# Expert tiles of 128 token slots instead of 256, index copies on VectorE, the gather issued two steps ahead

## The chip, the cores and the metric

One core of one Trainium2 chip. The metric is the device time of one execution in microseconds (us): the median of several runs, lower is better.

## The reference, cut to what matters

For 32 batches of 112 tokens with 256 features: layer norm, cross attention of 16 heads over 375 context rows, a residual sum, and then a mixture of experts on the normed tokens `h`:

```python
logits = flat @ router_w.T + router_b            # 3584 tokens, 8 experts
topk_vals, topk_idx = jax.lax.top_k(logits, 2)
topk_w = softmax(topk_vals)
for e in range(8):
    cw = sum(where(topk_idx == e, topk_w, 0))
    y = gelu(flat @ w1[e].T + b1[e])             # 256 -> 1024
    y = y @ w2[e].T + b2[e]                      # 1024 -> 256
    out = out + y * cw
return layernorm(out + h) * ln_w + ln_b
```

So 2 x 3584 = 7168 pairs of token and expert have to go through the two layers of their expert.

## The kernel before

Four stages follow each other, with a barrier of all engines between two.

**Attention** (0 to 705 us of the profiled execution) works batch by batch and writes the normed tokens to a DRAM tensor `rows`. It leaves the router's logits in SBUF. The diff does not touch its work.

**Routing** (`route_block`, 705 to 751 us) gives each pair a slot. The slots of an expert are contiguous and start at a multiple of the tile size `TS`; `NT` tiles of `TS` slots hold any distribution of the pairs. It makes three tables: `tile_expert` (the expert number of each tile), `take` (for each slot the row of `rows` to read; 128 slots a column, `NB` columns) and `put` (the row of a DRAM tensor `y` to write). With `TS` 256 there are 35 tiles and 70 columns.

**Experts** (`expert_block`, 751 to 1188 us) goes through the tiles in a software pipeline. `expert_steps` (L1086) calls the `step` of an engine for i = -1 to NT: the first four and the last few steps are written out, and those between are a loop with two steps in its body (`Fori`, L1091). In step i:

- TensorE (PE) first loads the expert numbers of tiles i and i-1 into registers (L1218, L1220). It transposes the gathered rows `xr` of tile i+1 into PSUM bank `tb` (L1210), in 128x128 blocks of float32. Then it goes over 8 chunks f of the 1024 hidden features. For each it computes `hb` of tile i, 2 halves of three matmuls, since both operands are split in a high and a low float16 part (L1242 to L1244: weights stationary, `TS` token columns moving). After it, for the same f, it adds to `yb` of tile i-1 (L1256 to L1258: 128 tokens stationary, 256 output columns moving; once for each 128 tokens, so twice with `TS` 256). The weights are addressed by a register, so in front of each trio of L1242 to L1244 stands a register instruction, and another within it.
- ScalarE computes the gelu of `hb` into `g` (L1280), two chunks a bank.
- VectorE splits `tb` into `xt`, high (L1297) and low (L1299), for tile i+1; splits `g` into `hh` (L1306) and `hl` (L1308), 4 times a step; and at the end scales `yb` of tile i-1 and adds the bias into `ys` (L1318).
- GpSimd (POOL) copies the indices of tile i+2 into `take_now` (L1162) and issues its gather, one indirect DMA for each 128 rows (L1166). Then it waits for `ys` of tile i-1, copies indices into `put_now` (L1174) and issues the scatter (L1178), again one for each 128 rows. In 32 of the steps it adds `ln_b` to a batch of `X` (L1192), which the last stage needs.

In the listings below, `ISA` on PE is the FUSED_REGOPS of the trace, and `REGISTER_ALU` its ALU_OP.

**Combine** (1188 to 1260 us) reads the two results of each token, weights them, sums, normalises and writes the output.

PE's inner part of a step:

```python
for a in range(HALVES):
    MM(out, w1h[:, e1, a, cols], xt[:, u, a, :], start=(a == 0), stop=False)
    MM(out, w1h[:, e1, a, cols], xt[:, u, HALVES + a, :], start=False, stop=False)
    last = MM(out, w1l[:, e1, a, cols], xt[:, u, a, :], start=False, stop=(a == HALVES - 1))
```

Of the kernel before, what the change touches and what calls it, by code (L numbers as in the profile page):

```python
# [31 lines left out]
P = 128  # L32
# [22 lines left out]
TS = 256  # L55
NT = (2 * B * S + E * (TS - 1)) // TS
NB = NT * TS // P
WIDTHS = (S, E, P, B, NB, NT * E)
# [22 lines left out]
def attention_block(nc, sems, ctx, t, keep_all, rows, w2_halves):  # L81
# [171 lines left out]
    def _(sp):  # L253
# [14 lines left out]
        sp.dma_start(keep_all["fixed"][:], t["fixed"]).then_inc(loaded["fixed"], 16)  # L268
# [610 lines left out]
def route_block(nc, sems, ctx, t, keep, rows, w2_halves):  # L879
# [9 lines left out]
    before32, falling, counting, value, spare, tile_start = (  # L889
        fixed[:, sum(WIDTHS[:k]):sum(WIDTHS[:k + 1])] for k in range(len(WIDTHS)))  # L890
    before32, falling, counting, value = before32[0:S], falling[0:S], counting[0:S], value[0:S]
    tile_start = tile_start[0:1].rearrange("p (n e) -> p n e", e=E)
# [10 lines left out]
    whole2 = sb("whole2", [S, E], I32)  # L903
    past_n = sb("past_n", [1, NT, 1], F32)
# [18 lines left out]
    w2_in, ones_set = sem("w2_in"), sem("ones_set")  # L923
# [8 lines left out]
    def _(sp):  # L932
        for n, name in enumerate(("w2h", "w2l")):
# [44 lines left out]
    def _(dve):  # L978
# [67 lines left out]
        tick(V.tensor_tensor(tile_start, tile_start, ends[0:1, :].unsqueeze(1).to_broadcast([1, NT, E]), ALU.is_ge))  # L1046
        tick(V.tensor_reduce(past_n[:], tile_start, AX.X, ALU.add))
# [35 lines left out]
def expert_steps(eng, step):  # L1083

    def edge(i):  # L1086
        step(i, i % 2, 0 <= i < NT, 1 <= i, i + 1 < NT, i + 2 < NT)
    for i in (-1, 0, 1, 2):
        edge(i)
    pairs = (NT - 5) // 2  # L1090
    with eng.Fori(0, pairs) as j:  # L1091
        for u in range(2):
            step(j * 2 + (3 + u), 1 - u, True, True, True, True)
    for i in range(3 + 2 * pairs, NT + 1):
        edge(i)

def expert_block(nc, sems, ctx, t, keep, rows, y):
# [6 lines left out]
    SUB = TS // P  # L1105
# [5 lines left out]
    xr = sb("xr", [P, 2, SUB, D], F32)  # L1111
# [5 lines left out]
    ys = sb("ys", [P, 2, SUB, D], F32)  # L1117
    take_now = sb("take_now", [P, 2, SUB], U32)
    put_now = sb("put_now", [P, 2, SUB], U32)

    tb = ps("tb", [P, HALVES * TS], F32)
    hb = [ps(f"hb{k}", [P, 512], F32) for k in range(2)]
    yb = [[ps(f"yb{u}{s}", [P, 512], F32) for s in range(SUB)] for u in range(2)]

# [3 lines left out]
    FP = FC // 2  # L1128
# [6 lines left out]
    take_first, take_set, put_set = sem("take_first"), sem("take_set"), sem("put_set")  # L1135
# [3 lines left out]
    def by_parity(b, u):  # L1139

        return (b - u) * 8 * SUB + 16 * SUB

    def blocks(index, i):
        return index[:, i * SUB:(i + 1) * SUB] if isinstance(i, int) else index[:, bass.ds(i * SUB, SUB)]
# [9 lines left out]
    def _(pool):  # L1154
        def gather(i, u):

            if isinstance(i, int) and i < 2:
                nc.gpsimd.tensor_copy(take_now[:, u, :], blocks(take, i)).then_inc(take_first, 1)
                pool.wait_ge(take_first, i + 1)
            else:  # L1160
                pool.wait_ge(turned, i - 1)
                nc.gpsimd.tensor_copy(take_now[:, u, :], blocks(take, i)).then_inc(take_set, 1)  # L1162
                pool.wait_ge(loaded, 48)
                pool.wait_ge(take_set, i - 1)
            for s in range(SUB):
                nc.gpsimd.indirect_dma_start(xr[:, u, s, :], None, rows,  # L1166
                                             bass.IndirectOffsetOnAxis(ap=take_now[:, u, s:s + 1], axis=0)).then_inc(rows_in[u], 16)
# [17 lines left out]
        def step(i, u, first, second, turn, load):  # L1185
            if load and (not isinstance(i, int) or i >= 0):
                gather(i + 2, u)
            if second:
                scatter(i - 1, 1 - u)
            if not isinstance(i, int) or 3 <= i < B + 3:  # L1190

                nc.gpsimd.tensor_tensor(X[:, i - 3, :], X[:, i - 3, :], ln_b[:], ALU.add).then_inc(biased, 1)  # L1192
# [3 lines left out]
        for u in range(2):  # L1196
            pool.wait_ge(y_stored[u], 16 * SUB * ((NT + 1 - u) // 2))

    @block.tensor
    def _(pe):  # L1200
# [13 lines left out]
        def step(i, u, first, second, turn, load):  # L1214
# [12 lines left out]
            for f in range(FC):  # L1227
                if f == 2 and turn and first and not at_once:
                    transpose(i, w)
                if first:  # L1230

                    n = f // 2
                    bank = hb[n % 2]
                    if f % 2 == 0:
                        if n >= 2:
                            pe.wait_ge(h_gelu[n - 2], i + 1)
                        else:
# [406 lines left out]
```

## Time and profile before

| | us |
|---|---|
| median of 3 runs | 1260.0 |
| lowest and highest run | 1259.72, 1263.72 |
| span of the profiled execution | 1260.2 |

| engine | busy us | share of the span |
|---|---|---|
| PE matmul | 1063.0 | 84% |
| PE weight load | 771.6 | 61% |
| VectorE (DVE) | 845.7 | 67% |
| ScalarE (ACT) | 577.7 | 46% |
| GpSimd (POOL) | 440.5 | 35% |

The span is the time from the first to the last instruction of that one execution. Matmuls are pipelined: one of 256 columns is recorded with 273 ns, but the next starts 109 ns after it, so the starts tell the pace and the busy share does not.
### The profile page before, as it was taken

Reading aid. Unit: us, or ns where it says so; the run is one execution under the profiler, and the core shown is the slowest. Engines: PE = TensorE matmul, PEld = TensorE weight load, DVE = VectorE, ACT = ScalarE, POOL = GpSimd, SP = SyncE. Lnnn points to the kernel's source line nnn. Section 1 sums busy time; section 2 is a strip of 40 time slices with the busy share of each in tenths; the row PEclk is TensorE's granted clock in tenths of the full one; section 3 lists DMA queues with packets and bytes.
Section 4 is the critical chain, followed back from the end, with each engine's and each line's share of the span. In section 5 each row is a group of like instructions: output and inputs, shape, how many; then the busy total and the mean of one; then the engine's idle time right before and its main releaser. Section 6 shows DMA issues by size and latency. Waiting matters only on the chain. (4 is left out here: it accounts for less than half of the span.)

```text
span 1260.2 us, 32311 instructions
## 1 busy us (share of the span) xinstructions
PE 1063.0 (84%) x10438; PEld 771.6 (61%) x10439; DVE 845.7 (67%) x2431; ACT 577.7 (46%) x1243; POOL 440.5 (35%) x497
## 2 busy tenths in 40 slices
PE   2599999999999999999999118999999999899471
PEld 1355556566666656666665117888888888778451
DVE  5676877777777777777775775555555556545278
ACT  3356666666666666666666002222222222222143
POOL 2232323232232323323230152444444444442355
PEclk9699999999999999999999558999999999999786
DMA  9645555555555655655542611111111111111395
GB/s 228 149 128 149 152 152 161 137 164 161 153 168 148 166 141 170 164 156 164 160 131 63 250 61 46 45 48 42 42 50 42 45 46 43 49 39 28 86 262 149
DMA packets 131791, 149.34 MB, mean 119 GB/s; under 512 B 37333, under 2 KB 117538, under 8 KB 130594
## 3 DMA queue, kind: packets, MB, share of 16 engines
q1 hardware_dynamic: 124002, 130.06, 37.8%
q0 software_dynamic: 6720, 18.36, 4.7%
q10 hardware_dynamic: 1024, 0.35, 0.2%
q8 instruction: 25, 0.41, 0.1%
q14 instruction: 20, 0.16, 0.0%
HBM read 94.03 MB, written 54.35 MB: 118 GB/s over the span
## 5 line engine op out<-in xcount | busy, mean ns | idle before, releaser
L577 DVE CUSTOM_DVE_ANT_0 sa<-sa,mask_add 112x375 f32<-112x375 f32 x512 | 270.2, 569 | 43.3 <-PE sa L744 42.6
L416 ACT ACTIVATE pt<-sb 125x448 f32<-125x448 f32 x384 | 208.3, 543 | 132.0 <-PE sb L759 128.6
L1280 ACT ACTIVATE g<-hb,b 128x256 f32<-128x256 f32 x280 | 117.3, 470 | 298.8 <-PE hb L1244 298.8
L744 PE MATMUL sa<-stack 96*112 96x375 f16 x512 | 168.2, 348 | 32.1 <-DMA stack<-spill 22.0
L1306 DVE CAST hh<-g 128x512 f16<-128x512 f32 x140 | 67.0, 478 | 156.1 <-ACT g L1280 155.8
L1242 PE MATMUL hb<-xt,w1h 128*128 128x256 f16 x560 | 153.9, 275 | 1.7 <-DVE xt L1299 1.7
L1244 PE MATMUL hb<-xt,w1l 128*128 128x256 f16 x560 | 154.1, 275 | 0.0
L1243 PE MATMUL hb<-xt,w1h 128*128 128x256 f16 x560 | 154.0, 275 | 0.0
L1256 PE MATMUL yb<-w2h,hh 128*128 x560 | 153.1, 273 | 0.0
L1257 PE MATMUL yb<-w2l,hh 128*128 x560 | 153.1, 273 | 0.0
L1258 PE MATMUL yb<-w2h,hl 128*128 x560 | 153.0, 273 | 0.0
L756 PE MATMUL sb<-mb,sel 126*128 126x448 bf16 x384 | 137.1, 357 | 13.8 <-DMA mb<-neg_top 12.4
L771 PE MATMUL ot<-pt,vt 125*17 125x112 f32 x3072 | 142.5, 265 | 0.4 <-ACT pt L416 0.2
L350 POOL TENSOR_TENSOR ctl<-ct,cth 128x750 f16<-128x750 f32 x32 | 51.7, 1617 | 257.4 <-ACT cth L401 257.2
L759 PE MATMUL sb<-stack 96*128 96x224 f16 x768 | 137.7, 260 | 0.0
L744 PEld LDWEIGHTS sa<-stack 96*112 96x112 f16 x512 | 64.8, 130 | 77.0 <-issue 26.1
L759 PEld LDWEIGHTS sb<-stack 96*128 96x128 f16 x768 | 76.3, 99 | 46.9 <-issue 0.8
L1308 DVE TENSOR_TENSOR hl<-g,hh 128x512 f16<-128x512 f32 x140 | 100.6, 718 | 4.8
L771 PEld LDWEIGHTS ot<-pt,vt 125*17 125x17 f32 x3072 | 52.8, 95 | 70.3 <-issue 64.9
L1166 POOL DMA_INDIRECT xr<-rows,take_now x70 | 73.3, 1047 | 38.3 <-POOL take_now L1162 26.7
L1178 POOL DMA_INDIRECT y<-ys,put_now x70 | 71.1, 1016 | 40.1 <-POOL put_now L1174 27.6
L365 POOL TENSOR_TENSOR qm<-qf,keep 128x448 f32<-128x448 f32 x32 | 36.2, 1130 | 123.1 <-ACT qf L439 123.1
(224 smaller groups left out, 2231.0 us busy)
## 6 DMA issues: line engine op xcount, KB each, us to landing
stack<-spill SPq DMA_DIRECT2D x192, 149.8 KB, 3.2
w_in<-in_w SPq DMA_DIRECT2D x32, 512.0 KB, 4.7
ct<-in_ctxT SPq DMA_DIRECT2D x32, 375.0 KB, 3.3
spill<-kh SPq DMA_DIRECT2D x64, 187.5 KB, 3.6
w_halves<-w_out SPq DMA_DIRECT2D x32, 256.0 KB, 3.3
spill<-qh SPq DMA_DIRECT2D x64, 112.0 KB, 2.5
y<-y SPq DMA_DIRECT2D x16, 448.0 KB, 11.0
spill<-kl SPq DMA_DIRECT2D x32, 187.5 KB, 3.8
```

The lines of the kernel that those rows point to most:

```text
L416: nc.scalar.activation(pt[0:KC, n % 4, :], sbk[n % NS][0:KC, 0:HG * S], ACT.Exp, scale=SCORE_SCALE).then_inc(b_exp[n], 1)
L577: V.tensor_tensor_reduce(sa[h % NA][0:S, 0:T], sa[h % NA][0:S, 0:T], mask_add[:], 1.0, -3.0e38, ALU.add, ALU.max, top[:, u, h:h + 1]).then ...
L744: MM(sa[h % NA][0:S, 0:T], stack[:, u, h // 2, T + q:T + q + S], stack[:, u, h // 2, 0:T], start=True, stop=True).then_inc(a_scored[h], 1)
L756: MM(sbk[n % NS][:, 0:HG * S].rearrange("p (h s) -> p h s", h=HG), sel[:], mb[:, w, g * HG:(g + 1) * HG, c, :], start=True, stop=False)
L759: last = MM(sbk[n % NS][:, 2 * S * q:2 * S * (q + 1)], stack[:, w, 2 * g + q, KC * c:KC * c + P], stack[:, w, 2 * g + q, T:ROW], start=Fal ...
L771: last = MM(ot[32 * j:32 * j + DV, g * S:(g + 1) * S], vt[:, w, c, HG * g + j, :], pt[0:KC, n % 4, j * S:(j + 1) * S], start=(c == 0), sto ...
L1242: MM(out, w1h[:, e1, a, cols], xt[:, u, a, :], start=(a == 0), stop=False)
L1243: MM(out, w1h[:, e1, a, cols], xt[:, u, HALVES + a, :], start=False, stop=False)
L1244: last = MM(out, w1l[:, e1, a, cols], xt[:, u, a, :], start=False, stop=(a == HALVES - 1))
L1256: MM(out, hh[:, w, f, tok], w2h[:, e2, f, :], start=(f == 0), stop=False)
L1257: MM(out, hh[:, w, f, tok], w2l[:, e2, f, :], start=False, stop=False)
L1258: last = MM(out, hl[:, w, f, tok], w2h[:, e2, f, :], start=False, stop=(f == FC - 1))
```

## The change

- `TS` is 128, so there are 63 tiles of one 128-row block each, and 63 columns in `take` and `put`. Every width of the expert stage that came from `TS` is halved: 128 token columns in L1242 to L1244, 256 in VectorE's splits, 128 in the gelu. The loop over blocks of 128 tokens is gone.
- PSUM: two banks `tb` instead of one double-sized, four banks `hb` instead of two, two `yb` instead of four. The transposes of tile i+1 wait for the split of tile i-1 instead of tile i, and a bank of `hb` waits for the gelu of the tile before.
- The gather of tile i+3 is issued at the head of step i, before the bias add and the scatter. VectorE copies the indices: `take_now` between the two splits of `tb`, `put_now` before `ys`, with the wait for the scatter of two tiles before ahead of it.
- The table of tile starts is loaded by a DMA of its own in the routing stage.
- The steps with the bias add are a loop of their own; a second loop has the rest.

```diff
-TS = 256
+TS = 128
...
         def scatter(i, u):
 
-            if not isinstance(i, int) or i >= 2:
-                pool.wait_ge(y_stored[u], by_parity(i - 2, u))
-            pool.wait_ge(y_out, i + 1)
-            nc.gpsimd.tensor_copy(put_now[:, u, :], blocks(put, i)).then_inc(put_set, 1)
+            made = counted(i + 1)
             pool.wait_ge(loaded, 48)
-            pool.wait_ge(put_set, i + 1)
-            for s in range(SUB):
-                nc.gpsimd.indirect_dma_start(y, bass.IndirectOffsetOnAxis(ap=put_now[:, u, s:s + 1], axis=0),
-                                             ys[:, u, s, :], None).then_inc(y_stored[u], 16)
+            pool.wait_ge(y_out, made)
+            nc.gpsimd.indirect_dma_start(y, bass.IndirectOffsetOnAxis(ap=put_now[:, u:u + 1], axis=0),
+                                         ys[:, u, :], None).then_inc(y_stored[u], 16)
...
-        def step(i, u, first, second, turn, load):
-            if load and (not isinstance(i, int) or i >= 0):
-                gather(i + 2, u)
+        def step(i, u, first, second, turn, load, bias):
+            if load:
+                gather(i + 3, 1 - u)
+            if bias:
+
+                nc.gpsimd.tensor_tensor(X[:, i - 3, :], X[:, i - 3, :], ln_b[:], ALU.add).then_inc(biased, 1)
             if second:
                 scatter(i - 1, 1 - u)
...
-            reached(pe, x_lo, i + 1)
+            reached(pe, x_lo, i)
             for a in range(HALVES):
-                for s in range(SUB):
-                    last = nc.tensor.transpose(tb[:, a * TS + s * P:a * TS + (s + 1) * P],
-                                               xr[:, w, s, a * P:(a + 1) * P], ident[:])
+                last = nc.tensor.transpose(tb[w][:, a * TS:(a + 1) * TS], xr[:, w, a * P:(a + 1) * P], ident[:])
...
-                    for s in range(SUB):
-                        out = yb[w][s][:, 0:D]
-                        tok = slice(s * P, (s + 1) * P)
-                        MM(out, hh[:, w, f, tok], w2h[:, e2, f, :], start=(f == 0), stop=False)
-                        MM(out, hh[:, w, f, tok], w2l[:, e2, f, :], start=False, stop=False)
-                        last = MM(out, hl[:, w, f, tok], w2h[:, e2, f, :], start=False, stop=(f == FC - 1))
+                    out = yb[w][:, 0:D]
+                    MM(out, hh[:, w, f, :], w2h[:, e2, f, :], start=(f == 0), stop=False)
+                    MM(out, hh[:, w, f, :], w2l[:, e2, f, :], start=False, stop=False)
+                    last = MM(out, hl[:, w, f, :], w2h[:, e2, f, :], start=False, stop=(f == FC - 1))
...
-                V.tensor_copy(high, tb[:]).then_inc(x_hi, 1)
+                V.tensor_copy(high, tb[w][:, 0:HALVES * TS]).then_inc(x_hi, 1)
+                if load:
+                    V.tensor_copy(take_now[:, w:w + 1], column(take, i + 3)).then_inc(take_set, 1)
                 dve.wait_ge(x_hi, i + 2)
-                V.tensor_tensor(low, tb[:], high, ALU.subtract).then_inc(x_lo, 1)
+                V.tensor_tensor(low, tb[w][:, 0:HALVES * TS], high, ALU.subtract).then_inc(x_lo, 1)
...
+                if not isinstance(i, int) or i >= 3:
+                    dve.wait_ge(y_stored[w], by_parity(i - 3, w))
+                V.tensor_copy(put_now[:, w:w + 1], column(put, i - 1)).then_inc(put_set, 1)
+                dve.wait_ge(put_set, i)
                 dve.wait_ge(y_done, i)
```

On PE, one half of a chunk f in the loop body before: a trio of L1242 to L1244, then the `yb` matmuls of two blocks of 128 tokens.

```order
L1242 ISA
L1242 MATMUL hb<-xt,w1h 128x256
L1243 MATMUL hb<-xt,w1h 128x256
L1244 REGISTER_ALU
L1244 MATMUL hb<-xt,w1l 128x256
L1256 ISA
L1256 MATMUL yb<-w2h,hh 128x256
L1257 REGISTER_ALU
L1257 MATMUL yb<-w2l,hh 128x256
L1258 MATMUL yb<-w2h,hl 128x256
L1256 MATMUL yb<-w2h,hh 128x256
L1257 MATMUL yb<-w2l,hh 128x256
```

The same place after (the lines are L1239 to L1241 and L1251 to L1253 there):

```order
L1239 ISA
L1239 MATMUL hb<-xt,w1h 128x128
L1240 MATMUL hb<-xt,w1h 128x128
L1241 REGISTER_ALU
L1241 MATMUL hb<-xt,w1l 128x128
L1251 ISA
L1251 MATMUL yb<-w2h,hh 128x256
L1252 REGISTER_ALU
L1252 MATMUL yb<-w2l,hh 128x256
L1253 MATMUL yb<-w2h,hl 128x256
```

A trio of `hb` keeps its two register instructions and has 128 columns instead of 256. Of the two trios of `yb` the one without register instructions is gone.

On POOL, the second step of the loop body before:

```order
L1162 ISA
L1162 COPY take_now<-take 128x2
L1166 DMA xr<-rows,take_now 128x256 x2
L1174 ISA
L1174 COPY put_now<-put 128x2
L1178 DMA y<-ys,put_now 16129x256 x2
L1192 ISA
L1192 TENSOR_TENSOR X<-X,ln_b 112x256
```

and after, the second step of the first loop's body:

```order
L1173 DMA xr<-rows,take_now 128x256
L1193 ISA
L1193 TENSOR_TENSOR X<-X,ln_b 112x256
L1163 REGISTER_ALU
L1181 DMA y<-ys,put_now 15233x256
```

The two index copies are gone from POOL, each DMA row is one DMA instead of two, and the bias add stands between gather and scatter. On PE the head of a step (the loads of L1218 and L1220, the transposes, the register instructions around them) has the same instructions in both kernels but for two transposes less.

## Rows read from the trace of the kernel before

**Rows 1.** The page: the span of the profiled execution.

```profile
span 1260.2 us, 32311 instructions
```

**Rows 2.** Windows, expert stage (length, busy of each engine, PEclk, DMA share, GB/s).

```profile
751.00:1188.00 437.00, 393.17 (x3500) 345.34 (x3500) 238.71 (x420) 118.61 (x282) 184.58 (x242) 0.97 0.15 45
```

**Rows 3.** Timeline, PE, 802 us (start, length, engine, line, operation [idle before]).

```profile
802.37 0.27 PE L1257 MATMUL yb<-w2l,hh 128*128 x1
802.48 0.27 PE L1258 MATMUL yb<-w2h,hl 128*128 x1
802.59 0.60 PE L1210 MATMUL tb<-ident3f,xr 128*128 128x128 f32 x4
803.03 0.27 PE L1242 MATMUL hb<-xt,w1h 128*128 128x256 f16 x1
```

**Rows 4.** Timeline, PE, heads of two other steps.

```profile
815.32 0.66 PE L1210 MATMUL tb<-ident3f,xr 128*128 128x128 f32 x4 [1.64 <-DMA xr<-rows,take_now]
...
1099.41 1.12 PE L1210 MATMUL tb<-ident3f,xr 128*128 128x128 f32 x4 [4.02 <-DMA xr<-rows,take_now]
```

**Rows 5.** Groups of PE, 769.7 to 1151.9 us.

```profile
L1210 PE MATMUL tb<-ident3f,xr 128*128 128x128 f32 x127 | 21.1, 288 | 24.8 <-DMA xr<-rows,take_now 24.7
```

**Rows 6.** By line: PE's sequencer (PEldq), from 769.3 us and from 762.3 us.

```profile
L1242 PEldq FUSED_REGOPS  x6: 46/46/51, 769.4 to 771.1; - x6
...
L1256 PEldq FUSED_REGOPS  x3: 46/46/46, 769.9 to 771.3; - x3
...
L1242 PEldq FUSED_REGOPS  x3: 46/46/46, 762.4 to 762.9; - x3
```

**Rows 7.** Timeline, PE, end of the step before the head at 871 us.

```profile
873.07 0.27 PE L1258 MATMUL yb<-w2h,hl 128*128 x1
```

**Rows 8.** By line: PE's sequencer at three heads, 871, 1061 and 860 us.

```profile
L1218 PEldq FUSED_REGOPS  x2: 42/96/151, 871.2 to 871.7; - x2
...
L1220 PEldq SEQ_ASSERT  x1: 18/18/18, 872.5 to 872.5; - x1
...
L78 PEldq ALU_OP  x1: 32/32/32, 1061.2 to 1061.2; - x1
...
L1242 PEldq FUSED_REGOPS  x1: 51/51/51, 1061.4 to 1061.4; - x1
...
L1091 PEldq ALU_OP  x1: 32/32/32, 859.8 to 859.8; - x1
...
L1206 PEldq FUSED_REGOPS  x1: 60/60/60, 861.7 to 861.7; - x1
```

**Rows 9.** Timeline: both ends of the expert stage.

```profile
758.17 1.09 PE L1210 MATMUL tb<-ident3f,xr 128*128 128x128 f32 x4 [14.08 <-DMA xr<-rows,take_now]
...
769.72 0.27 PE L1242 MATMUL hb<-xt,w1h 128*128 128x256 f16 x1
...
1178.38 0.27 PE L1258 MATMUL yb<-w2h,hl 128*128 x1
```

**Rows 10.** Groups of the expert stage, 751 to 1188 us.

```profile
L1280 ACT ACTIVATE g<-hb,b 128x256 f32<-128x256 f32 x280 | 117.3, 470 | 298.8 <-PE hb L1244 298.8
L1308 DVE TENSOR_TENSOR hl<-g,hh 128x512 f16<-128x512 f32 x140 | 100.6, 718 | 4.8
L1166 POOL DMA_INDIRECT xr<-rows,take_now x70 | 73.3, 1047 | 38.3 <-POOL take_now L1162 26.7 <-issue 10.7 <-POOL take_now L1158 0.9
...
L1306 DVE CAST hh<-g 128x512 f16<-128x512 f32 x140 | 67.0, 478 | 156.1 <-ACT g L1280 155.8
...
L1242 PEld LDWEIGHTS hb<-xt,w1h 128*128 x560 | 55.2, 99 | 8.5 <-issue 2.1
...
L1192 POOL TENSOR_TENSOR X<-X,ln_b 112x256 f32 (+1 forms) x32 | 24.1, 753 | 0.8
L1297 DVE CAST xt<-tb 128x512 f16<-128x512 f32 x35 | 23.9, 683 | 17.7 <-PE tb L1210 17.7
```

**Rows 11.** Timeline, PE, routing stage.

```profile
742.04 2.05 PE L973 MATMUL lists<-in_block,is_row 112*128 112x70 f16 x32 [6.03 <-DVE is_row L1043]
```

More of the change, by code:

```diff
@@ L932, in _ @@
     def _(sp):
+        sp.dma_start(tile_start[:].rearrange("p n e -> p (n e)"),
+                     t["fixed"][0:1, sum(WIDTHS):sum(WIDTHS) + NT * E]).then_inc(starts_in, 16)
         for n, name in enumerate(("w2h", "w2l")):
@@ L1086, in edge @@
     def edge(i):
-        step(i, i % 2, 0 <= i < NT, 1 <= i, i + 1 < NT, i + 2 < NT)
+        step(i, i % 2, 0 <= i < NT, 1 <= i, i + 1 < NT, i + 3 < NT, 3 <= i < B + 3)
     for i in (-1, 0, 1, 2):
         edge(i)
-    pairs = (NT - 5) // 2
-    with eng.Fori(0, pairs) as j:
+    with eng.Fori(0, B // 2) as j:
         for u in range(2):
-            step(j * 2 + (3 + u), 1 - u, True, True, True, True)
-    for i in range(3 + 2 * pairs, NT + 1):
+            step(j * 2 + (3 + u), 1 - u, True, True, True, True, True)
+    rest = (NT - 3 - 3 - B) // 2
+    with eng.Fori(0, rest) as j:
+        for u in range(2):
+            step(j * 2 + (3 + B + u), 1 - u, True, True, True, True, False)
+    for i in range(3 + B + 2 * rest, NT + 1):
         edge(i)
@@ L1116, in expert_block @@
     hl = sb("hl", [P, 2, FC, TS], F16)
[L1117 to L1123, printed above, removed]
+    ys = sb("ys", [P, 2, D], F32)
+    take_now = sb("take_now", [P, 2], U32)
+    put_now = sb("put_now", [P, 2], U32)
+    tb = [ps(f"tb{u}", [P, 512], F32) for u in range(2)]
+    hb = [ps(f"hb{k}", [P, 512], F32) for k in range(FP)]
+    yb = [ps(f"yb{u}", [P, 512], F32) for u in range(2)]
     ident_in, loaded, biased = sem("e_ident_in"), sem("e_loaded"), sem("e_biased")
@@ L1134, in expert_block, with column @@
     y_stored = [sem(f"y_stored{u}") for u in range(2)]
-    take_first, take_set, put_set = sem("take_first"), sem("take_set"), sem("put_set")
+    take_set, put_set = sem("take_set"), sem("put_set")
     block = ctx.enter_context(nc.Block())
     def by_parity(b, u):
-        return (b - u) * 8 * SUB + 16 * SUB
-    def blocks(index, i):
-        return index[:, i * SUB:(i + 1) * SUB] if isinstance(i, int) else index[:, bass.ds(i * SUB, SUB)]
+        return (b - u) * 8 + 16
+    def column(index, i):
+        return index[:, i:i + 1] if isinstance(i, int) else index[:, bass.ds(i, 1)]
     @block.sync
@@ L1206, in transpose, with step @@
             pe.wait_ge(rows_in[w], by_parity(i + 1, w))
-            reached(pe, x_lo, i + 1)
+            reached(pe, x_lo, i)
             for a in range(HALVES):
-                for s in range(SUB):
-                    last = nc.tensor.transpose(tb[:, a * TS + s * P:a * TS + (s + 1) * P],
-                                               xr[:, w, s, a * P:(a + 1) * P], ident[:])
+                last = nc.tensor.transpose(tb[w][:, a * TS:(a + 1) * TS], xr[:, w, a * P:(a + 1) * P], ident[:])
             last.then_inc(turned, 1)
-        def step(i, u, first, second, turn, load):
+        def step(i, u, first, second, turn, load, bias):
             w = 1 - u
@@ L1268, in _, with step @@
         nc.scalar.activation(warm[:], b1[:, 0, 0:1], ACT.Gelu)
-        def step(i, u, first, second, turn, load):
+        def step(i, u, first, second, turn, load, bias):
             if first:
@@ L1288, in _, with step @@
         V = nc.vector
-        def step(i, u, first, second, turn, load):
+        V.tensor_copy(take_now[:], take[:, 0:2]).then_inc(take_set, 1)
+        def step(i, u, first, second, turn, load, bias):
             w = 1 - u
@@ L1314, in step @@
                     dve.wait_ge(loaded, 48)
-                if not isinstance(i, int) or i >= 3:
-                    dve.wait_ge(y_stored[w], by_parity(i - 3, w))
-                for s in range(SUB):
-                    last = V.scalar_tensor_tensor(ys[:, w, s, :], yb[w][s][:, 0:D], 1.0 / WE, b2[:, e2, :],
-                                                  ALU.mult, ALU.add)
-                last.then_inc(y_out, 1)
+                V.scalar_tensor_tensor(ys[:, w, :], yb[w][:, 0:D], 1.0 / WE, b2[:, e2, :],
+                                       ALU.mult, ALU.add).then_inc(y_out, 1)
         expert_steps(dve, step)
```

54 lines of the change are left out of this document (24 added, 30 removed).

## The prediction

> **What bounds the kernel now.** I read the page first, then the stretches by stage, then TensorE (PE) matmul by matmul in the timeline, and last its sequencer's own records by line. The span is 1260.2 us [rows 1], 0.2 above the median of the runs (1260.0), so I add to 1260.2. The change touches the expert stage, 751 to 1188 us, where PE is busy 393 of 437 us at a granted clock of 0.97 and every other engine is busy about half the time or less [rows 2]. Inside a step PE's matmuls start 0.11 us apart (802.37, 802.48; 0.109 on the average of a step, and 256 columns at 2.4 GHz are 0.107), and four transposes between two steps make the step from the last yb start to the first hb start 0.55 us when nothing is late [rows 3]. So an undisturbed step is 96 x 0.109 + 0.44 = 10.9 us. In some steps the head is longer: the transposes wait for the gathered rows, 1.64 us or even 4.02 us [rows 4]; over 32 heads this is 24.7 us [rows 5].
>
> The view that decides is the sequencer's. Each trio of matmuls on a new weight address is preceded by a FUSED_REGOPS and split by an ALU_OP. When the sequencer is ahead of nothing but its own queue, after a head, nine FUSED_REGOPS (six of L1242, three of L1256) start from 769.4 to 771.3: eight intervals, 0.24 us each. It is no property of the array: with PE at half clock three of them also come 0.24 us apart, 762.4 to 762.9 [rows 6]. The array needs 0.327 us for three 256-column matmuls, so now the sequencer runs ahead and its heads are hidden: it loads the two expert numbers from 871.2 to 872.5 while the array is still in the step before, whose last matmul starts at 873.07 [rows 7, 8].
>
> **The sequencer's step.** Head, second step of a loop body: 1.3 us of loads (871.2 to 872.5), 0.1 to the next record, 0.1 for the wait on two semaphores ahead of the transposes, 0.2 from the register record to the first FUSED_REGOPS of the step (1061.2 to 1061.4): 1.7 us. Head, first step of a body: the loop's branch and the loads take 859.8 to 861.7, 1.9 us, and 0.4 more as above: 2.3 us [rows 8]. Then the trios. Before, a step has 8 x (2 of hb, 1 of yb with register work, and one more of yb that has none); after, 8 x (2 of hb, 1 of yb). Both are 24 trios with register work: 24 x 0.24 = 5.76, plus 0.1 for one extra semaphore record. A step costs the sequencer 7.6 or 8.1 us, mean 7.85, **before and after alike**. Before it lies under 10.9 us of array; after it does not.
>
> **The array's step after the change.** 48 hb matmuls of 128 columns, at half of 0.109: 2.62 us; 24 yb matmuls of 256: 2.62; two transposes 0.22: 5.5 us. PE therefore waits for its sequencer, and the step is 7.85 us.
>
> **The sum.**
> - Steps. From the first hb matmul of step 1 (769.72) to the last matmul (1178.38) there are 408.7 us now [rows 9]. After: 62 step intervals. 56 are in the two loops (28 pairs): 56 x 7.85 = 439.6. The six at the edges have no branch, and two of them fewer loads: about 7.4 each, 44.5. The last step has only yb: 24 x 0.109 = 2.6. Together 486.7: **+78.0 us**. The gather waits (24.7) are gone in this, and it is still longer.
> - Start. From 758.17 to 769.72 are 11.55 us [rows 9]. Two transposes and half-size casts (0.68 us for 512 columns [rows 10], about 0.38 for 256) save 1.2; step 0 has 48 matmuls of 0.107 at half clock, 5.1 us, where twice the columns now take some 7 (partly at full clock, an estimate), and its next head is shorter by two transposes, 2.4 together; one gather fewer stands ahead of the first rows, but they arrive beside a large bias load, 0.3. **-3.9**.
> - End. The last scatter is now one, not two, and its index is there: ys is one operation of two (0.35, half of the 0.7 of a 512-wide one), one issue of 1.05 with the 0.3 before it goes (10.7 over 35), and POOL's wait for its own index copy, 0.8 (26.7 over 33) [rows 10]. **-2.5**.
> - Routing: the block list is 63 wide, not 70, and the tile table 504 instead of 280 on one partition: some -0.5 and +0.3 by the lengths of VectorE's operations (an estimate), **-0.2**. The table's own load ends far ahead of its use.
> - Nothing for VectorE: per step 2 x 0.4 for xt, 4 x (0.3 + 0.42) for the splits (less than the 0.478 and 0.718 of the double width), 0.42 for ys, two index copies of 0.2, loads of 0.8 partly beside these: 5.9 us, under 7.85. If PE's step fell to 5.6, VectorE would be next. ScalarE: 8 x at most 0.47 = 3.8. POOL: one gather and one scatter of 1.05 with 0.3 between, 0.75 for the bias in 32 steps: under 4 [rows 10]. The gather is issued about 3 us into step i and needed at the head of step i+2, 12 us later. New waits: on VectorE the put copy waits for the scatter of two tiles before, with ys and the next xt casts queued behind it, but that scatter was issued more than a step ago; on POOL the gather waits for VectorE's take copy, with bias and scatter queued behind it, and POOL has 4 us to spare.
>
> 1260.2 + 78.0 - 3.9 - 2.5 - 0.2 = 1331.6: I say **1331**, slower by 71 us.
>
> Bounds. What no row shows is a 128-column matmul of a fresh 128-column weight. Below stands 0.054 (half of 0.109), above it the 0.099 us that one weight load is recorded with [rows 10]; the nearest row is 32 pairs of 70 columns in 2.05 us, 0.06 each, at half clock [rows 11], so the load is no floor of 0.099, and I take 0.054. But even at 0.099 the array's step is 48 x 0.099 + 2.62 + 0.22 = 7.6 us, just under the sequencer's. The sum does not hang on it. What it hangs on is 24 x 0.24 and the heads: 0.235 instead of 0.24, and heads shorter by 0.3, give 62 x 0.42 = 26 us less (1305); 0.25 and one more semaphore record per step give 62 x 0.34 = 21 more (1352).
>
> **Rivals.**
> A. *The array sets the pace* (6%). If the 0.24 us came from somewhere else, say from records that wait for queue space, the step would be 5.5: 62 x 5.5 + 2.6 = 343.6, -65.1 for the steps, and with the -6.6 of the other terms **1189**. For it: PE is the busiest engine and columns fall by 10% (3360 x 256 to 1512 x 256 and 3024 x 128). Against it: 0.24 at both clocks. It decides from the point where a trio takes the sequencer less than 0.2 us.
> B. *The weight loads set it, with the sequencer hidden* (4%): a pair of load and matmul between 0.054 and 0.099, say 0.076, gives 48 x 0.076 + 2.62 + 0.22 = 6.5 a step and 1260.2 + (403.0 + 2.6 - 408.7) - 6.6 = **1250**. The Trainium skill (TensorE: Matmul & The Clock Gate, section Back-to-back issue gap) gives about 81 ns a matmul for such pairs at 128 columns; by that, an estimate from the page, a step would be 6.7 us and the time about 1263, and under a sequencer's step of 7.85 it would change nothing.
> C. *The clock falls* (4%). PE would idle 2.35 us in each step of 7.85, most of it at the head. Now an idle of 1.64 us left the clock up: the four transposes behind it took 0.66. After 4.02 us they took 1.12, half clock [rows 4]. At half clock the array's step is 48 x 0.107 + 24 x 0.213 + 0.44 = 10.7: 62 x (10.7 - 7.85) = +177, **1508** if it stays down. Against it: no idle of the new step is near 4 us. The same page (section A second HAM failure mode: psum-queue depth-cycling) says that frequent short idles between groups of matmuls can make the clock swing; of this trace, the idle of 1.64 us and the clock behind it speak against it.
> D. *The gather stays late* (4%): POOL is held by something else and each head waits as now, up to 0.9 us: 62 x 0.9 = +56, **1387**. Against: under 4 us of POOL in 7.85, and a lead of two steps.
> My forecast holds 82%: the cadence is seen dozens of times and none of the 24 trios loses its register work.
>
> **Range and chances.** Its own bounds are 1305 to 1352; I widen to 1300 and 1358 for heads that I read to 0.1 us only. A, C, D and most of B lie outside. About 0.3% (4 us) is what a measurement of this kernel can tell from no change. Faster by more: A and a third of B, 0.08. Within: 0.01. Slower: 0.91.
>
> **What would show it.** Right: FUSED_REGOPS records of PE evenly 0.24 us apart through whole steps, PE idle between trios and about 2 us at the head, put down to no other engine; no wait for xr; step pairs of 15.7 us; PE clock at full. Wrong: trios 0.16 us apart and PE dense (A), evenly spaced matmuls at 0.08 to 0.1 (B), matmul records of 0.3 us and more (C), a releaser DMA xr at the heads (D).

## The result, and the profile after

| | us |
|---|---|
| after, median of 4 runs (lowest, highest) | 1337.5 (1331.1, 1345.0) |
| before, median of 4 runs (lowest, highest) | 1259.9 (1256.4, 1263.7) |
| ratio, 95% interval | 1.061, 1.055 to 1.068 |
| span of the profiled execution after | 1343.2 |

The change made the kernel 6.1% slower. The profiled execution is the slowest of the four, 7.5 us above their median; the comparison of the two traces below is made against it, 1343.2 against 1260.2: 83.0 us more.

The page and the windows first. The window below (length, then busy time of PE, weight load, VectorE, ScalarE and POOL, granted clock, DMA share, GB/s) goes from the first `hb` matmul of step 1 to the last matmul of the stage. It answers to [rows 2], whose window also holds the start of the stage: PE was busy 393 of 437 us there and is 419 of 497 here, so most of the added time is not work of PE.

```profile
span 1343.2 us, 37849 instructions
```
```profile
761.00:1258.00 497.00, 419.20 (x4610) 345.86 (x4610) 286.78 (x805) 155.47 (x497) 148.48 (x153) 0.96 0.10 32
```

The groups of PE from 761.2 to 1242 us (line, engine, operation, count, then busy and mean ns, then idle before and what ended it). The transposes now wait 75.8 us for "issue", that is for nothing that the profile shows on another engine; the gather, which ended 24.7 us of idle time at this place before [rows 5], is gone from the row:

```profile
L1212 PE MATMUL tb<-ident3f,xr 128*128 128x128 f32 x122 | 25.1, 288 | 75.9 <-issue 75.8
```

PE's sequencer by line, one step (913.0 to 918.8 us) and the head behind it. This answers to [rows 6, 8]: 24 FUSED_REGOPS and 24 ALU_OP spread over the whole step, then two loads of an expert in a row.

```profile
L1239 PEldq FUSED_REGOPS  x16: 46/46/51, 913.0 to 918.4; - x16
L1251 PEldq FUSED_REGOPS  x8: 46/46/46, 913.6 to 918.7; - x8
...
L1241 PEldq ALU_OP  x16: 32/32/32, 913.1 to 918.6; - x16
L1252 PEldq ALU_OP  x8: 32/32/32, 913.7 to 918.8; - x8
...
L1219 PEldq TENSOR_LOAD <-tile_expert x1: 303/303/303, 919.5 to 919.5; - x1
...
L1221 PEldq TENSOR_LOAD <-tile_expert x1: 308/308/308, 920.2 to 920.2; - x1
```

The timeline of PE around the same head (start, length, line, [idle before]). Read it against the rows above: the last matmul starts at 919.01, and nothing comes until the sequencer has done its branch and both loads. Before the change the array was still at work when the loads ended [rows 7, 8].

```profile
918.90 0.27 PE L1252 MATMUL yb<-w2l,hh 128*128 x1
919.01 0.27 PE L1253 MATMUL yb<-w2h,hl 128*128 x1
921.07 0.41 PE L1212 MATMUL tb<-ident3f,xr 128*128 128x128 f32 x2 [1.79 <-issue]
921.32 0.22 PE L1239 MATMUL hb<-xt,w1h 128*128 128x128 f16 x1
```

The other engines are not what PE waits for. ScalarE's gelu waits 332 us for PE (299 before [rows 10]), and POOL, busy 148 of the 497 us above, waits for VectorE ahead of its scatters (waits from 751 to 1240 us by engine and line: us in total, times, longest):

```profile
ACT g L1275 <- PE hb L1241: 332.3, 242, 4.0
POOL y L1181 <- DVE take_now L1296: 178.9, 30, 7.3
```

**Where the 83.0 us are.** From the first hb matmul of step 1 to the last matmul of the stage the change took 495.9 us (761.47 to 1257.36) where 408.7 were [rows 9]: +87.2. What lies ahead of 761.47 is 8.25 us shorter, and what lies behind the last matmul is 4.0 us longer (85.8 against 81.8). Sum 83.0.

```profile
753.90 0.66 PE L1212 MATMUL tb<-ident3f,xr 128*128 128x128 f32 x2 [14.21 <-DMA xr<-rows,take_now]
...
761.47 0.23 PE L1239 MATMUL hb<-xt,w1h 128*128 128x128 f16 x1
...
1257.36 0.27 PE L1253 MATMUL yb<-w2h,hl 128*128 x1
```

### The profile page after: what moved, and what is told of

It is laid out like the page before. It is cut to its first block and busy times, and to the rows that moved or that the text cites. A ratio compares the mean times of both kernels' runs of the same rounds, so it can differ in the third digit from the quotient of the medians.

```text
span 1343.2 us, 37849 instructions
## 1 busy us (share of the span) xinstructions
PE 1096.3 (82%) x11600; PEld 778.3 (58%) x11601; DVE 896.4 (67%) x2829; ACT 618.7 (46%) x1467; POOL 409.1 (30%) x413
## 5 line engine op out<-in xcount | busy, mean ns | idle before, releaser
L1275 ACT ACTIVATE g<-hb,b 128x128 f32<-128x128 f32 x504 | 157.8, 364 | 342.9 <-PE hb L1241 342.6
L1239 PE MATMUL hb<-xt,w1h 128*128 128x128 f16 x1008 | 208.2, 227 | 2.4 <-DVE xt L1298 1.2
L1241 PE MATMUL hb<-xt,w1l 128*128 128x128 f16 x1008 | 207.8, 226 | 0.0
L1240 PE MATMUL hb<-xt,w1h 128*128 128x128 f16 x1008 | 207.4, 226 | 0.0
L1305 DVE CAST hh<-g 128x256 f16<-128x256 f32 x252 | 86.4, 343 | 159.8 <-ACT g L1275 159.5
L1251 PE MATMUL yb<-w2h,hh 128*128 x504 | 145.4, 288 | 1.2 <-issue 0.6
L1252 PE MATMUL yb<-w2l,hh 128*128 x504 | 141.8, 281 | 0.0
L1253 PE MATMUL yb<-w2h,hl 128*128 x504 | 141.7, 281 | 0.0
L1307 DVE TENSOR_TENSOR hl<-g,hh 128x256 f16<-128x256 f32 x252 | 116.8, 464 | 8.6
L1239 PEld LDWEIGHTS hb<-xt,w1h 128*128 x1008 | 100.2, 99 | 22.4 <-issue 4.2
L1240 PEld LDWEIGHTS hb<-xt,w1h 128*128 x1008 | 102.4, 102 | 5.9
L1241 PEld LDWEIGHTS hb<-xt,w1l 128*128 x1008 | 101.4, 101 | 0.4
## 6 DMA issues: line engine op xcount, KB each, us to landing
y<-y SPq DMA_DIRECT2D x16, 448.0 KB, 13.7
```

Of the source, the lines that this page charges most:

```text
L1251: MM(out, hh[:, w, f, :], w2h[:, e2, f, :], start=(f == 0), stop=False)
L1252: MM(out, hh[:, w, f, :], w2l[:, e2, f, :], start=False, stop=False)
L1253: last = MM(out, hl[:, w, f, :], w2h[:, e2, f, :], start=False, stop=(f == FC - 1))
L1275: last = nc.scalar.activation(g[:, n % 2, k * TS:(k + 1) * TS], hb[n][:, k * TS:(k + 1) * TS], ACT.Gelu, bias=b1[:, e1, 2 * n + k:2 * n + ...
```

## The experiments

The theory under test (S): PE's sequencer paces the steps, 0.24 us for each trio of matmuls on fresh weight addresses and 1.7 to 2.3 us for a head, and the array, weight loads, clock and gather are covered. The expectations call the rivals W (array or weight loads), C (clock) and G (gather). "Step" is the mean time from one step's first hb matmul to the next one's in the profiled execution, over all but the first steps and the last. Each ratio is to the kernel before, measured beside it on the same chip. It is the ratio on record, which can differ from the quotient of the medians: most for the gather ahead, 0.976 against 0.979 (1229.1 to 1255.3), so differences of 0.3% between ratios are not to be read. "Against after" divides the ratio by 1.061, and as both have an interval of about 0.6% each way, it is known to about 0.8%.

| kernel | median us | ratio to before | against after | step us |
|---|---|---|---|---|
| after | 1337.5 | 1.061 | | 7.99 |
| expert fixed, 128 | 1196.6 | 0.953 | 0.898 | 5.79 |
| one load less, 128 | 1308.0 | 1.043 | 0.983 | 7.60 |
| one load more, 128 | 1376.2 | 1.097 | 1.034 | 8.64 |
| wide yb, 128 | 1275.1 | 1.016 | 0.958 | 7.03 |
| scatter first, 128 | 1335.1 | 1.061 | 0.999 | 8.00 |
| light, 128 | 1227.5 | 0.976 | 0.920 | 6.32 |
| expert fixed, no bias, 128 | 1199.0 | 0.943 | 0.889 | 5.52 |
| light, no bias, 128 | 1243.8 | 0.978 | 0.922 | 6.25 |
| before | | 1 | | 11.96 |
| one load less, 256 | 1258.6 | 1.001 | | 11.91 |
| expert fixed, 256 | 1269.2 | 1.001 | | 12.01 |
| gather ahead, 256 | 1229.1 | 0.976 | | 11.01 |
| gather ahead, scatter first, 256 | 1245.5 | 0.981 | | 11.24 |

Both "no bias" kernels, "expert fixed, 256" and "gather ahead, scatter first" ran on a chip where the kernel before took 1268.1 us, not 1254 or 1255: compare ratios, not medians.

**1. The expert fixed: the register work gone.**

```diff
-            if first:
-                e1 = pe.value_load(tile_expert[0:1, bass.ds(i, 1)], min_val=0, max_val=E - 1)
-            if second:
-                e2 = pe.value_load(tile_expert[0:1, bass.ds(i - 1, 1)], min_val=0, max_val=E - 1)
+            e1 = e2 = 0
```

> The changed kernel, with the expert of every tile's matmuls set to number 0 when the program is built; it leaves out the choice of the expert, so a step has the same 92 matmuls on the same shapes but TensorE's sequencer loads no expert and works out no address. Theory S (the sequencer's 0.24 us for each three matmuls paces a step of 7.97 us): the step falls to what the array or VectorE allow, 5.5 to 6.3 us, so the time is 105 to 155 us under the changed kernel's, about 1182 to 1232 us. Rival W (loading weights of 128 rows paces the matmuls): the matmuls are no closer together than now, and the time is the same within 1%. Rival C (the clock that falls at the heads costs the time): gain of some 2 us for the falls seen, no more. Rival G (the late gather): no change.

Measured 0.898 of after, some 137 us less. (A step has 48 + 24 + 2 = 74 matmuls, not the 92 of the expectation.) The timeline of PE across a head shows the array's own pace, which the kernel before could not show: 128-column matmuls 0.055 us apart, 256-column ones 0.11, and no gap at the head.

```profile
936.30 0.27 PE L1250 MATMUL yb<-w2h,hl 128*128 128x256 f16 x1
936.41 0.38 PE L1212 MATMUL tb<-ident3f,xr 128*128 128x128 f32 x2
936.71 0.22 PE L1236 MATMUL hb<-xt,w1h 128*128 128x128 f16 x1
936.76 0.22 PE L1237 MATMUL hb<-xt,w1h 128*128 128x128 f16 x1
936.82 0.22 PE L1238 MATMUL hb<-xt,w1l 128*128 128x128 f16 x1
936.87 0.22 PE L1236 MATMUL hb<-xt,w1h 128*128 128x128 f16 x1
```

Each of these has its own weight load, so a load with its matmul needs no more than 0.055 us at 128 columns, and rival W falls. It is not the fixed address that makes them so fast: the kernel after, where its array works off what is queued, has matmuls with run-time addresses equally far apart (918.40 and 918.46, 909.02 and 909.08). The same edit on the kernel before:

> The kernel before with the expert of every tile's matmuls set to number 0 when the program is built; it leaves out the choice of the expert. Theory S: with 256 slots the array paces at 10.9 us a step, the sequencer's 24 x 0.24 us and its head are hidden, so what stays is the wait for the gather, and the time falls by 0.5% at most (the same edit took 130 to 140 us from the kernel of 128 slots). Rival W: a fixed weight address makes matmuls faster in themselves; then it gains here as well, 30 us or more.

It took nothing off (1.001, 0.998 to 1.004). The lists of instructions say that the register work is the same in both kernels; the pair of runs says that only under 128 slots is it on the path. This is the pair that settles the cause.

**2. One load of the expert less, or more.** The dose of one term, in both directions.

```diff
+            known = held.get("i") == i - 1 if isinstance(i, int) else u == 0
             if second:
-                e2 = pe.value_load(tile_expert[0:1, bass.ds(i - 1, 1)], min_val=0, max_val=E - 1)
+                e2 = held["e"] if known else pe.value_load(tile_expert[0:1, bass.ds(i - 1, 1)], min_val=0, max_val=E - 1)
```

> The changed kernel with every second step (and those outside the loop) using the expert that the step before it had loaded for the same tile, instead of loading it again: one load of an expert less in 33 of 63 steps, everything else alike. Theory S: each such load is some 0.65 us of the sequencer's time at a head (the head with two loads 1.73 to 2.3 us), all of it on the path, so 33 x 0.65 = 21 us less, 0.984 of the changed kernel. Rivals W and G: these lie on the array or the DMA queue, the head's work is covered, no change. Rival C: less idle at the head and fewer falls of the clock, but only some 2 us.

```diff
+            if first and second:
+                pe.value_load(tile_expert[0:1, bass.ds(i, 1)], min_val=0, max_val=E - 1)
```

> The changed kernel with one more load of an expert at the head of each step on TensorE's sequencer, whose value nobody uses. Theory S: +0.65 us in each of 62 steps, +40 us, 1.03 of the changed kernel. If the array (W), VectorE or the gather (G) paced the steps, up to 1 us of it would be covered: no change. Rival C: the idle of the array at the heads grows from 2.1 to 2.7 us, so that the clock falls in nearly all steps in place of a sixth; if a step at half clock costs more than the 0.2 us now seen, the time grows by more than 45 us.

> The kernel before with every second step using the expert that the step before had loaded: one load of an expert less in 19 of 35 steps, everything else alike. Theory S: with 256 slots the array is 10.9 us behind in a step and the sequencer's head of 1.7 to 2.3 us is hidden under matmuls that are already queued, so no change within 0.3%; if the head were on the path there too, 19 x 0.65 = 12 us less.

The step fell by 0.39 (expected 0.35) and rose by 0.65 (expected 0.65); against after 0.983 (some 23 us less) and 1.034 (some 45 us more). With 256 slots the load saved was worth nothing: 1.001, 0.999 to 1.004. The group row of the kernel with a load more, as above for after: idle for "issue" 103.5 in place of 75.8 us, and the transposes are longer (313 ns against 288), as the clock falls more often: 27 times in the stage, after 12 in the kernel after. It does not fall in nearly all steps, as rival C had it. The step grew by the 0.65 us of the load, so the 15 more falls cost nothing that shows.

```profile
L1212 PE MATMUL tb<-ident3f,xr 128*128 128x128 f32 x122 | 27.7, 313 | 103.5 <-issue 103.5
```

**3. Fewer register instructions, the same columns.**

```diff
-                    MM(out, hh[:, w, f, :], w2h[:, e2, f, :], start=(f == 0), stop=False)
-                    MM(out, hh[:, w, f, :], w2l[:, e2, f, :], start=False, stop=False)
-                    last = MM(out, hl[:, w, f, :], w2h[:, e2, f, :], start=False, stop=(f == FC - 1))
+                        return MM(yb[w][:], hh[:, w, f, :], w2[:, e2, f, :, :].rearrange("p k d -> p (k d)"),
+                                  start=(f == 0), stop=(f == FC - 1))
...
+                    last = MM(yb[w][:, 0:D], hl[:, w, f, :], w2[:, e2, f, 0, :], start=False, stop=False)
...
+                V.scalar_tensor_tensor(ys[:, w, :], yb[w][:, D:2 * D], 1.0 / WE, ys[:, w, :],
```

> The changed kernel with the high and low parts of w2 side by side in one tensor, so that the second layer takes one matmul of 512 columns and one of 256 for each of 8 blocks of F, in place of three of 256: the same columns, 8 matmuls and 8 register instructions fewer in a step on TensorE's sequencer (its FUSED_REGOPS stays, its ALU_OP goes), and one VectorE operation of about 0.42 us more to add the two halves. Theory S: 8 x 0.1 to 0.12 us less in a step, 62 steps, 50 to 58 us less, 0.957 to 0.963 of the changed kernel. If the array paced (W): the same columns, so no change. If VectorE paced: 62 x 0.42 = 26 us slower.

0.958 of after, some 57 us less, and the step 0.96 us shorter: eight ALU_OPs, 0.12 us each. Eight matmuls and their weight loads went with them, but the sequencer's records put the price on the register instructions. In the kernel after, an `hb` trio takes 0.124 us from FUSED_REGOPS to ALU_OP with two matmuls between (913.798 to 913.922) and 0.113 us from there to the next FUSED_REGOPS with one (914.035). In the kernel before, the three added matmuls of a `yb` without register work hardly lengthen the interval (769.863 to 770.110 and 770.583 to 770.820: 0.247 and 0.237 us, where an `hb` trio takes 0.24). The array's columns and VectorE's work say "no change" or "slower", so neither paced.

**4. The gather later.** POOL's scatter put ahead of the gather.

> The changed kernel with POOL's step put back in the old order, the scatter ahead of the gather: the gather is asked for up to 8 us later, still more than one step of 8 us before its rows are transposed. Theory S: its landing (some 2 to 4 us) is covered anyway, no change within 0.5%. Rival G (the gather's arrival is part of what the steps last): the heads of the steps wait for x rows, up to 2 us in each step, 1% to 9% slower.

0.999 of after. The group row is worth a look, since by it alone one would go wrong:

```profile
L1212 PE MATMUL tb<-ident3f,xr 128*128 128x128 f32 x122 | 25.6, 293 | 75.6 <-issue 54.5 <-DMA xr<-rows,take_now 20.8
```

Part of the idle time (20.8 us) is now put down to the gather, because the last rows landed about when the sequencer came to ask for them; the total is 75.6 against 75.9 us. One head did wait for the gather, 3.30 us at 1199.94, and its step took 10.0 us; once in the stage it does not show in the time. A releaser that changes while the sum stays is no new cost.

**5. Three sequencer costs off together ("light").** The expert's number loaded once for two steps, the wide matmuls of 3, and no bounds check at run time on the number:

```diff
+            def expert(n):
+                return nc.s_assert_within(pe.value_load(tile_expert[0:1, bass.ds(n, 1)]), 0, E - 1,
+                                          skip_runtime_bounds_check_because="tile_expert is clamped to E - 1")
```

> The changed kernel with three of the sequencer's costs taken off together: the expert loaded once for two steps, the second layer's matmuls 512 wide (8 register instructions fewer in a step), and no bounds check at run time on the expert's number. Theory S: 7.97 - 0.9 (the wide matmuls) - 0.35 (half a load) - 0.2 to 0.5 (the checks) = 6.2 to 6.5 us for a step, so 91 to 110 us less than the changed kernel, 1227 to 1246 us, unless VectorE (5.9 + 0.42 us of work in a step) becomes what paces it: then 6.5 to 6.9 us and 1245 to 1270 us. Rivals W, C and G: no change, or 26 us slower by VectorE's added operation.

0.920 of after, some 108 us less, and 0.976 (0.971 to 0.981) of the kernel before. With 128 slots and a lighter sequencer the computation is the same and faster than before the change. From the first load to the second it is now 0.47 us (927.04 to 927.51), where the kernel after took 0.75 (919.46 to 920.21).

```profile
L1223 PEldq TENSOR_LOAD <-tile_expert x2: 303/308/312, 927.0 to 927.5; - x2
L1223 PEldq FUSED_REGOPS  x1: 46/46/46, 927.4 to 927.4; - x1
```

What paces it now was asked with the next pair.

**6. VectorE beside POOL's addition.** With the expert fixed, steps of 5.52 us stood where POOL adds no ln_b to X, and 5.95 or 6.21 in most where it does. The timeline of that kernel, VectorE and POOL (start, length):

```profile
919.40 0.43 DVE L1304 TENSOR_TENSOR hl<-g,hh 128x256 f16<-128x256 f32 x1
919.56 1.11 POOL L1173 DMA_INDIRECT xr<-rows,take_now  x1 [0.30 <-issue]
920.01 0.91 DVE L1302 CAST hh<-g 128x256 f16<-128x256 f32 x1 [0.18 <-ACT g L1272]
920.69 0.81 POOL L1193 TENSOR_TENSOR X<-X,ln_b 112x256 f32 x1
920.96 0.83 DVE L1304 TENSOR_TENSOR hl<-g,hh 128x256 f16<-128x256 f32 x1
921.71 0.28 DVE L1302 CAST hh<-g 128x256 f16<-128x256 f32 x1
```

The cast that takes 0.28 us by itself takes 0.91, and the subtraction 0.83 in place of 0.43, beside POOL's addition. All 32 casts and all 32 subtractions that meet such an addition are that long and no other is (0.39 and 0.43 at most). The cast's record overlaps the addition's by 0.23 us only, and POOL's spans are rough, so it takes the run without the addition to tell. Cut to one column of 256:

```diff
-                nc.gpsimd.tensor_tensor(X[:, i - 3, :], X[:, i - 3, :], ln_b[:], ALU.add).then_inc(biased, 1)
+                nc.gpsimd.tensor_tensor(X[:, i - 3, 0:1], X[:, i - 3, 0:1], ln_b[:, 0:1], ALU.add).then_inc(biased, 1)
```

> The changed kernel with the expert fixed to number 0, as in the first run, and POOL's addition of ln_b to a block of X (32 steps of the expert stage) cut to one column of 256; it leaves out the choice of the expert and that addition. With the expert fixed, the trace showed steps of 5.52 us where POOL had no such addition and 5.95 to 6.21 us where it had, with VectorE's casts of g at 0.81 to 0.92 us beside it in place of 0.28. Theory S2 (once the sequencer is free the array paces at 5.52 us, and VectorE beside POOL's addition is what exceeds it): all steps 5.5 us, some 28 x 0.55 = 15 us less than with the expert fixed alone, 0.987 of it. Rival: the slow steps come from something else of the first half, then no change.

> The kernel with the three sequencer costs taken off, and POOL's addition of ln_b to a block of X cut to one column of 256 (the rest of that addition is left out). Its steps are 5.78 and 6.75 us in turn for most of the stage and 6.0 and 6.9 us in a part of it. Theory S: the sequencer still paces it (its array needs 5.5 us, and VectorE's 11 operations and 2 copies some 6.0 us without the addition beside them), so 0 to 4 us less. Rival V (VectorE paces): 32 x 0.5 = 16 us less.

With the expert fixed the steps became 5.52 us throughout, and the ratio to before went from 0.953 to 0.943: 0.990, expected 0.987. The two were on different chips, and the intervals (0.948 to 0.957, 0.939 to 0.948) meet, so the total alone would not carry it; the steps do. The lengths of 5.95 and 6.21 are gone, and no cast takes over 0.47 us.

In the light kernel the same cut gave nothing in the ratio (0.978 after 0.976) and 0.07 us in the step, some 4 us in all. Its group rows, with the addition and without, say why: VectorE's 8.2 us at the heads went, and "issue" took most of their place (15.4 to 21.9).

```profile
L1214 PE MATMUL tb<-ident3f,xr 128*128 128x128 f32 x120 | 23.8, 280 | 23.7 <-issue 15.4 <-DVE xt L1310 8.2
```
```profile
L1214 PE MATMUL tb<-ident3f,xr 128*128 128x128 f32 x122 | 24.3, 281 | 21.9 <-issue 21.9
```

So even there the sequencer paces, with VectorE right behind.

**7. The other half of the change alone.** The kernel before with 256 slots, VectorE's index copies, two banks tb and the gather two steps ahead:

```diff
-            if load and (not isinstance(i, int) or i >= 0):
-                gather(i + 2, u)
-            if second:
-                scatter(i - 1, 1 - u)
+            if load:
+                gather(i + 3, 1 - u)
...
+            if second:
+                scatter(i - 1, 1 - u)
```

> The kernel before (35 tiles of 256 slots) with the other half of the change alone: the index copies on VectorE, two transpose banks, and the gather asked for two steps ahead at the head of POOL's step. The steps stay bound by the array (10.9 us). Theory S (size of the tile alone made it slower; the other half is worth what waits it removes): the 24.7 us that the transposes wait for the gather go, and with them the clock's falls behind them, so 20 to 30 us less than the kernel before, 1230 to 1240 us. Rival G (the gather can't be sooner, as the queue is busy with the scatter): 0 to 10 us less. If VectorE's added copies were what made the changed kernel slow: no gain or slower here too.

0.976 (0.971 to 0.981), some 31 us less than before by the ratio, 26 by the medians. The group row, to be held beside [rows 5]:

```profile
L1209 PE MATMUL tb<-ident3f,xr 128*128 128x128 f32 x132 | 20.2, 276 | 1.3 <-issue 0.8
```

The 24.7 us of waits are gone; the steps are 10.91 to 11.2 us, 11.01 on the average against 11.96, and 33 x 0.95 is 31 us. With the scatter put first again:

> The kernel of 256 slots with the gather two steps ahead, its scatter put back ahead of the gather in POOL's step. Theory: what the 256-slot steps gained came from the distance of two steps, not from the place in the step; the gather then is asked for up to 10 us later with 11 us still in hand, so no change within 0.3% of the one with the gather first. Rival: the place matters, and the transposes wait again: up to 26 us slower, back at the kernel before.

0.981 against 0.976, intervals 0.977 to 0.985 and 0.971 to 0.981, on two chips. The total does not tell no change from half a per cent. In single profiled executions, the steps are 11.24 against 11.01, with single ones of 11.6 to 14.0 among many of 10.92. So the distance of two steps gives most of the gain (11.96 to 11.24) and the place in the step perhaps the rest; expected was no change, so that was at best nearly right.

## Why the prediction was right, and which steps of it missed

- **The cause**, right: the sequencer's work per step is the same in both kernels, hidden under 10.9 us of array before and bare after. Edit 1 on both kernels shows it, edits 2 and 3 give its terms one by one.
- **The size of a step**, forecast 7.85 us, measured 8.00 on the average of the 56 in the loops (7.65 to 7.69 and 8.25 in turn where nothing disturbs, 7.97). **This term was too small, by 8.3 us in all.** The heads are right: 2.3 us with the branch (from 918.92, the branch's first record, to 921.20, the next step's first FUSED_REGOPS) and 1.7 without. The trios were mis-sized: 24 x 0.24 + 0.1 = 5.86, while the sequencer needs 5.96 (912.96 to 918.92), since some intervals are 0.27 us and not 0.24. That is 0.1 us x 56 = 5.6 us. Under 2 us are the clock's, below; the rest stands in longer steps at the start of each loop (8.53 and 8.51 in place of 8.25), whose cause was not looked for.
- **The edges**, forecast 7.4 us each, measured 7.58 and 8.04 at the start and 7.67, 7.74, 7.50 and 6.98 at the end, 1.0 us more in all. Steps together 495.9 against 486.7.
- **The start**: forecast -3.9 from the first transposes to the first hb matmul of step 1, measured 7.57 against 11.55 us, -4.0. But those transposes began 4.3 us earlier than before (753.90 against 758.17). It is not shown to be the change's: among the profiled executions they begin anywhere from 743.8 to 767.1 us with 128 slots, and from 750.9 to 766.4 with 256.
- **The end**: forecast -2.5, and the profile has +4.0 behind the last matmul. Up to the last stage's first instruction it is shorter, as said: 6.7 us (1257.36 to 1264.08) against 9.7. The last stage itself took 79.1 us against 72.1, its reads of y landing after 13.7 us instead of 11.0. Over the profiles of all kernels here the tail behind the last matmul is 81.8 to 87.2 us with 256 slots and 80.6 to 86.8 with 128: the kernel before happened to show a short one. Why the reads vary was not found.
- **Rival A** (the array paces) and **B** (the weight loads), set low, and neither came: the array's step is 48 x 0.056 + 24 x 0.109 + 0.22 = 5.52 us, as forecast (5.5), and it is what is left once the register work is away. The price taken for a 128-column matmul with a fresh weight, 0.054 us, was nearly exact; the upper end, 0.099, was not. The 81 ns a matmul of the Trainium skill (TensorE: Matmul & The Clock Gate, section Back-to-back issue gap) does not hold here: 56 ns in a stream of loads and matmuls.
- **Rival C** (the clock falls), set aside on the ground that no idle is near 4 us: **this step missed in part.** The clock did fall behind some heads:

```profile
905.14 0.54 PE L1212 MATMUL tb<-ident3f,xr 128*128 128x128 f32 x2 [1.78 <-issue]
905.47 0.31 PE L1239 MATMUL hb<-xt,w1h 128*128 128x128 f16 x1
905.58 0.31 PE L1240 MATMUL hb<-xt,w1h 128*128 128x128 f16 x1
...
909.02 0.22 PE L1239 MATMUL hb<-xt,w1h 128*128 128x128 f16 x1
909.08 0.22 PE L1240 MATMUL hb<-xt,w1h 128*128 128x128 f16 x1
```

  The matmuls are 0.11 us apart, half clock, up to some 908.7, and 0.055 apart from 909.02, where the array works off what the sequencer has queued meanwhile. So the slack that costs the kernel its time also absorbs the fall: the step's matmuls end later (912.23), the next idle is 0.25 us instead of 1.2, and of the steps without a branch eight are 7.85 to 7.88 us in place of 7.65 to 7.69, 0.2 us each, under 2 us in all. There are 12 such falls in the stage, each 0.1 to 1.7 us after a head that began with 1.74 to 1.79 us of idle. At 905.14 the transposes are already slow (0.54 us); behind the 1.79 us at 921.07 they are not (0.41), but the granted clock is 0.50 from 923 to 925. Behind 1.79 us at 889.22 and at 937.19 it stayed at 1.00 through the step, so the length of the idle alone does not tell. The Trainium skill (TensorE: Matmul & The Clock Gate, section A second HAM failure mode: psum-queue depth-cycling) has it that frequent short idles between groups of matmuls make the clock swing; this trace agrees in that it swings, at a cost that is small here.
- **Rival D** (the gather stays late) did not come: no wait for xr in the steady steps, and asking up to 8 us later cost one wait of 3.30 us (edit 4).
- **VectorE**, forecast at 5.9 us a step and "next": it did keep up with 5.52 us steps, so its work was put too high, except beside POOL's addition, which the prediction counted on POOL alone.
- **The sum** of the profiled execution is 1343.2 against 1331.6 (the median of the runs is 1337.5): +9.2 of steps, -4.1 ahead of them (nearly all of it the early start of the stage), +6.5 behind the last matmul. The early start and the long tail were not foreseen, and neither is shown to be the change's; that they nearly cancel is luck.

## What to carry to other kernels

Smaller tiles cut columns, not instructions: before halving a tile, divide the step by the number of matmuls that take a run-time address and hold that against the sequencer's own records, which the busy shares leave out. If PE is idle for "issue", count the register instructions and loads of its sequencer, and take some away on both versions: that tests it. And price the halves of a change apart; here the gather two steps ahead is worth 2.4% by the ratio (2.1% by the medians), and the rest of the change, the tile size above all, cost over 8% beside it. Either remedy (256 slots with the gather ahead, or 128 slots with the wide matmul, one load for two steps and no bounds check at run time) ends as far under the kernel before.

## What the runs showed of the hardware

- A matmul's run-time weight address costs the sequencer about 0.12 us for each register instruction that stands with it (0.237 us between pairs; eight fewer made a step 0.96 us shorter), and this at either clock of the array (922.025 to 922.262 at full, 923.002 to 923.239 at half). A load of a value from memory into a register costs it 0.65 us with its bounds check (what one more added to each step), and some 0.3 less without (0.47 us from load to load in place of 0.75).
- 128-column matmuls with a fresh 128x128 weight each ran 0.055 to 0.056 us apart at full clock, though each load is recorded with 98 ns (the kernel with the expert fixed).
- VectorE's fp32 to fp16 cast (0.28 us) took up to 0.92 us, and its subtraction of two SBUF tiles 0.83 instead of 0.43, beside an addition of POOL; with that addition cut to a column they did not. The Trainium skill (GPSIMD Engine Reference, its table of the engine's figures, row SBUF interfaces) says that GpSimd shares its SBUF interfaces with VectorE, with contention for VectorE instructions in a 2-port mode or with two SBUF inputs; for the subtraction, which has two, the trace agrees. In which mode the cast ran no run here shows.
- The array's granted clock fell to half within 1.7 us after 12 heads with idles of 1.74 to 1.79 us, and not after 15 others with idles of 1.73 to 1.81. With one more load at each head (idles up to 2.47 us) it fell 27 times.
